# One transpose and two scaled copies for a pair's row maxima, in place of two transposes and one copy

### Which function is being tuned?

```python
q = (x @ wq.T).reshape(B, L, NH, HD)              # 128 tokens, 16 heads of 16
k = (memory_tokens @ wk.T).reshape(B, M, NH, HD)  # 2048 keys
v = (memory_tokens @ wv.T).reshape(B, M, NH, HD)
attn = jnp.einsum('blhd,bmhd->bhlm', q, k) * scale
attn = jnp.where(memory_mask[:, None, None, :], attn, -jnp.inf)
attn = jax.nn.softmax(attn, axis=-1)
attn = jnp.nan_to_num(attn, nan=0.0)
out = jnp.einsum('bhlm,bmhd->blhd', attn, v).reshape(B, L, C)
```

### Which lines change?

Each head of a pair gets a key row of its own for its maximum, so the stacks have 99 rows. VectorE writes the two maxima into columns 96 and 97 of one tile of 98 columns, and one transpose turns them into rows 96 and 97. ScalarE copies both rows once for each head, with a scale for each row taken from the constants: -1 for the head's own row and 0 for the other's.

```diff
-ONES_ROW, MASK_ROW = ROWS, ROWS + 1
-KROWS = ROWS + 2
+MAX_ROW, MASK_ROW = ROWS, ROWS + 2
+KROWS = ROWS + 3
...
-    c[ONES_ROW, C_KS], c[ONES_ROW, C_KB] = 0.0, 1.0
+    for j in range(2):
+        c[MAX_ROW + j, C_KS], c[MAX_ROW + j, C_KB] = 0.0, 1.0
+        c[MAX_ROW + j, C_M0 + j] = -1.0
...
-        part_max, row_max = sb("part_max", [P, NPIECE]), sb("row_max", [P, 2, ONES_ROW + 1])
+        part_max, row_max = sb("part_max", [P, NPIECE]), sb("row_max", [P, MASK_ROW])
...
-            load(mask_u8[ONES_ROW:MASK_ROW + 1, :], mask2, "mask")
+            load(mask_u8[MAX_ROW:KROWS, :], mask3, "mask")
...
                 act.wait_ge(mx_turned, p + 1)
-                nc.scalar.activation(qstack[ONES_ROW:ONES_ROW + 1, p, :, :],
-                                     ps[ONES_ROW:ONES_ROW + 1, max_bank(p), 0:2 * T].rearrange("o (j t) -> o j t", j=2),
-                                     ACT.Copy, scale=-1.0).then_inc(mx_kept, 1)
+                rows = slice(MAX_ROW, MASK_ROW)
+                for j in range(2):
+                    nc.scalar.activation(qstack[rows, p, j, :], ps[rows, max_bank(p), 0:T], ACT.Copy,
+                                         scale=cs[rows, C_M0 + j:C_M0 + j + 1]).then_inc(mx_kept, 1)
...
-                r = slice(ONES_ROW, KROWS)
+                r = slice(MAX_ROW, KROWS)
...
-            link(nc.gpsimd.memset(qstack[ONES_ROW:KROWS, :, :, :].bitcast(F32), 1.0))
-            nc.gpsimd.memset(qstack[ONES_ROW:ONES_ROW + 1, :, :, :].bitcast(F32), 0.0).then_inc(q_rows, 1)
+            link(nc.gpsimd.memset(qstack[MAX_ROW:KROWS, :, :, :].bitcast(F32), 1.0))
+            nc.gpsimd.memset(qstack[MAX_ROW:MASK_ROW, :, :, :].bitcast(F32), 0.0).then_inc(q_rows, 1)
...
-                for j in range(2):
-                    last = nc.tensor.transpose(ps[0:ONES_ROW + 1, max_bank(p), j * T:(j + 1) * T], row_max[:, j, :],
-                                               ident)
-                last.then_inc(mx_turned, 1)
+                nc.tensor.transpose(ps[0:MASK_ROW, max_bank(p), 0:T], row_max[:], ident).then_inc(mx_turned, 1)
...
-                    pe.wait_ge(mx_kept, p + 1)
+                    pe.wait_ge(mx_kept, 2 * p + 2)
...
-                    nc.vector.tensor_scalar(row_max[:, j, ONES_ROW:ONES_ROW + 1], part_max[:, a - 1:a], part_max[:, a:a + 1],
+                    nc.vector.tensor_scalar(row_max[:, MAX_ROW + j:MAX_ROW + j + 1], part_max[:, a - 1:a], part_max[:, a:a + 1],
                                             FLOOR, ALU.max, ALU.max).then_inc(rowmax, 1)
```

More of the change, by code:

```diff
@@ L86, in constants, with perceiver_layer @@
     return c
-def perceiver_layer(nc, x, ctxT, mask2, cst, norm_w, wk, wv, wqg, wo, wqkv, wo2, bo, lams, wr, wgu, wdn, out):
+def perceiver_layer(nc, x, ctxT, mask3, cst, norm_w, wk, wv, wqg, wo, wqkv, wo2, bo, lams, wr, wgu, wdn, out):
     with ExitStack() as ctx:
@@ L1205 @@
         "ctxT": _turned(a["ctx_2048"][0]),
-        "mask2": np.broadcast_to(a["mask_BxS2_bk0"], (2, S)),
+        "mask3": np.broadcast_to(a["mask_BxS2_bk0"], (3, S)),
         "cst": constants(),
```

### Where does the old version spend its time?

One profiled execution on the slowest core, in us unless ns is written; L12 is line 12 of the kernel. 1 busy time (PEld: TensorE's weight loads), 2 busy tenths in 40 slices (PEclk: granted clock), 3 DMA queues, 4 the chain that ended last, 5 costly groups with the idle time before them and its releaser, 6 DMA issues.

```text
span 170.3 us, 3373 instructions
## 1 busy us (share of the span) xinstructions
PE 160.3 (94%) x1344; PEld 133.0 (78%) x1344; DVE 109.6 (64%) x191; ACT 88.6 (52%) x158; POOL 115.9 (68%) x79
## 2 busy tenths in 40 slices
PE   7799999989999999999979999997998999999993
PEld 7677799978878888888767873496796888888883
DVE  2489498787996888887023659889445455344442
ACT  3276544347867777777766064050181395444440
POOL 1237999519800699999999599968920069999800
PEclk9999999999999999999999999999999999999999
DMA  5980069899999999006008400000290696000000
GB/s 165 329 305 3 4 123 192 183 212 217 206 231 206 394 412 416 35 0 250 0 4 323 169 8 0 0 0 0 67 425 4 179 329 233 0 4 0 0 0 31
DMA packets 6435, 24.10 MB, mean 142 GB/s; under 512 B 1298, under 2 KB 1810, under 8 KB 4628
## 3 DMA queue, kind: packets, MB, share of 16 engines
q1 hardware_dynamic: 5876, 22.84, 43.6%
q10 hardware_dynamic: 544, 1.05, 1.8%
HBM read 17.47 MB, written 0.13 MB: 103 GB/s over the span
## 4 chain that ended last, share of the span: by engine, by line
PE 73%; DVE 10%; DMA 6%; POOL 4%; ACT 3%; issue 2%; DVEq 0%; POOLq 0%; ACTq 0%
PE ps L575 28%; PE ps L675 9%; PE ps L689 8%; PE ps L648 7%; PE ps L874 7%; PE ps L792 4%; DVE part_max L982 4%; DMA ctx_raw<-in_ctxT 3%; PE ps L812 3%; DMA gate_up<-in_wgu 3%; PE ps L858 2%; POOL gate_up_lo L503 1%; PE ps L725 1%; POOL prod L527 1%; ACT gate_up_hi L364 1%
## 5 line engine op out<-in xcount | busy, mean ns | idle before, releaser
L982 DVE TENSOR_REDUCE part_max<-ps 128x1 f32<-128x1024 f32 x32 | 37.9, 1218 | 8.8 <-PE ps L648 8.7
L354 ACT ACTIVATE probs<-ps 128x512 f32<-128x512 f32 x64 | 35.3, 596 | 13.8 <-PE ps L675 13.6
L503 POOL TENSOR_TENSOR gate_up_lo<-gate_up,gate_up_hi 128x1024 fp32r<-128x1024 f32 x16 | 37.8, 2386 | 0.3
L508 POOL TENSOR_TENSOR down_lo<-down,down_hi 128x1024 fp32r<-128x1024 f32 x8 | 19.0, 2401 | 10.2 <-DVE th L1170 9.8
L689 PE MATMUL ps<-probs,vals 128*32 128x128 f32 x512 | 17.7, 276 | 0.0
L1169 DVE SCALAR_TENSOR_TENSOR th<-th,ps 128x512 f32<-128x512 f32 x8 | 5.5, 688 | 16.2 <-ACT th L419 16.2
L689 PEld LDWEIGHTS ps<-probs,vals 128*32 128x32 f32 x512 | 12.9, 109 | 2.4
L629 PE MATMUL ps<-cs 128*128 128x128 f32 x114 | 14.7, 276 | 0.0
L629 PEld LDWEIGHTS ps<-cs 128*128 128x128 f32 x114 | 13.8, 192 | 0.7 <-issue 0.7
L419 ACT ACTIVATE th<-ps,half_rstd 128x512 f32<-128x512 f32 x8 | 5.5, 688 | 16.0 <-PE ps L575 16.0
L460 POOL TENSOR_SCALAR kstack_b<-mask_u,cs 2x2048 fp32r<-2x2048 uint8 x4 | 8.2, 2058 | 5.8 <-PE ps L575 5.5
(11 more groups left out here) (193 smaller groups left out, 348.7 us busy)
## 6 DMA issues: line engine op xcount, KB each, us to landing
gate_up<-in_wgu SPq DMA_DIRECT2D x8, 1024.0 KB, 6.7
down<-in_wdn SPq DMA_DIRECT2D x8, 512.0 KB, 4.2
kstack_a<-k_hi SPq DMA_DIRECT2D x8, 256.0 KB, 4.4
kstack_b<-k_hi SPq DMA_DIRECT2D x8, 256.0 KB, 5.2
ctx_raw<-in_ctxT ACTq DMA_DIRECT2D x2, 512.0 KB, 6.5
ctx_raw<-in_ctxT SPq DMA_DIRECT2D x2, 512.0 KB, 8.1
kstack_a<-k_lo SPq DMA_DIRECT2D x4, 256.0 KB, 4.8
kstack_b<-k_lo SPq DMA_DIRECT2D x4, 256.0 KB, 4.9
```

The costliest lines, as they stand in the source:

```text
L354: nc.scalar.activation(probs[g % PT][:], ps[:, score_bank(g), :], ACT.Exp).then_inc(expd, 1)
L503: nc.gpsimd.tensor_tensor(gu_lo[e][:, kc, :], gu_w[e][:, kc, :], gu_hi[e][:, kc, :].bitcast(F32), ALU.subtract).then_inc(gu_lo_done, 1)
L508: nc.gpsimd.tensor_tensor(dn_lo[e][:], dn_w[e][:], dn_hi[e][:].bitcast(F32), ALU.subtract).then_inc(dn_lo_done, 1)
L982: nc.vector.tensor_reduce(part_max[:, a:a + 1], ps[:, 2 * (a % 2):2 * (a % 2) + 2, :], AX.XY, ALU.max).then_inc(piece_max, 1)
```

### How fast was the old version?

| | |
|---|---|
| median of 3 runs | 172.98 us (172.51 to 173.0) |
| the profiled execution's own time | 172.11 us |
| span of the profile | 170.3 us |
| busy: TensorE (PE), weight loads (PEld) | 160.3 us, 133.0 us |
| busy: VectorE (DVE), ScalarE (ACT), GpSimd (POOL) | 109.6, 88.6, 115.9 us |
| chain that ended last, by engine | PE 73%, DVE 10%, DMA 6%, POOL 4%, ACT 3% |
| granted TensorE clock | 1.0 of full speed |

### Faster or slower?

Run time stayed within half a per cent, up by 0.5%.

The changed kernel took 173.52 us (median of 20 runs, 172.59 to 175.47) and the kernel before 172.69 us (20 runs): a ratio of 1.005, interval 1.0028 to 1.0073. That is slower by 0.83 us, with 0.48 to 1.26 us inside the interval. Two runs of the changed kernel, 175.28 and 175.47 us, were in a slower state and are left out of the ratio. In the profiled executions the time went from 172.11 to 172.93 us and the span from 170.3 to 171.1 us.

A forecast was written before the change was run, and what follows sets the result against it. The prediction took ScalarE's chain to end last, or level with TensorE's, around each new pair. Seven times 0.2 us added 1.4 us to the time before, for a forecast of 174.3 us, range 172.8 to 175.5.

The forecast's parts named there:

- the transpose taken out buys nothing: Attention loop, each new pair: one transpose less is worth at most 0.16 us, nothing where ScalarE's chain ends last.
- a copy of 128 columns with a scale column is nearly as long as a plain one of 256: ScalarE's copies of the maxima: 0.27 us for 128 columns, perhaps 92 ns more with the column; plain 256 columns 0.38 us.
- The extra of 0.2 us a pair: ScalarE's two copies instead of one: 0.16 us more a pair, 0.35 with the column's price, less some overlap; 0.2 taken.
- seven pairs pay: Pairs 1 to 6 pay at the second score chunk, pair 7 at the copy itself; pair 0 hidden; 1.4 us.

### Why was the prediction right, and what of it was mis-sized?

**The cause.** The kernel got slower because ScalarE's one copy of a pair's maxima became two with a scale read from a column. The two take 0.61 us where the one took 0.38, and they lie in the chain that ends last behind each turn. (A turn is the transpose of a pair's maxima; every other round of the loop has one.) That chain is ScalarE's: an exponential, the copy, and the next exponential, which frees the score bank that TensorE needs. In all eight kernels, read at one turn each, TensorE's group of four score matmuls ended 0.55 to 0.56 us after that exponential, however many transposes there were and however long the copies took. With one plain copy in the otherwise changed kernel the time is that of before (172.37 us beside 172.5, ratio 0.9996). With the old rows and both transposes kept, and only the two scaled copies brought in, the loss is there in full (173.81 us beside 172.5, ratio 1.0096). Cutting the two copies into four costs 2%. In every one of these kernels two rounds got longer by what the pair's copies got longer, to within 0.02 us: by 0.04 us for copies that took 0.05 more (two plain ones), by 0.22 for 0.23 (two scaled ones), by 0.52 for 0.53 (four).

**That the transpose taken out buys nothing: right in the loop, not ahead of it.** It was put at 0.16 us at most, on TensorE's side of a tie that ScalarE's side decides. It does shorten its own round by 0.11 us, and TensorE then waits as much longer at the second two of the new pair's four score matmuls. With a second transpose put back into the changed kernel the two rounds still took 6.69 us. All the weight loads of the scores together waited 2.1 us for exponentials from 36 to 86 us into the kernel before, and 4.0 us in the changed one (us in total, times, longest):

```profile
PEld ps L675 <- ACT probs L354: 2.1, 9, 0.6
```

```profile
PEld ps L675 <- ACT probs L357: 4.0, 15, 0.9
```

The first pair's turn comes before the loop, among the value projections, and there TensorE itself is last: the chain that ended last runs through that turn, with 0.22 us before the change and 0.11 us after. Its rows before and after:

```profile
35.85 0.38 PE L657 MATMUL ps<-cs,row_max 128*97 128x128 f32 x2
```

```profile
35.26 0.27 PE L659 MATMUL ps<-cs,row_max 128*98 128x128 f32 x1
```

From that turn to the first score it was 2.04 us before (35.85 to 37.89) and 1.91 us after (35.26 to 37.17); with the second transpose put back it was 2.03 us (35.81 to 37.84). So the transpose taken out buys 0.13 us once in a run, which the prediction did not count.

**That a copy of 128 columns with a scale column is nearly as long as a plain one of 256: right.** The prediction read 92 ns for the column off two copies of 256 columns, 476 and 384 ns. Measured at 128 columns: 353 ns with the column and 262 ns without. The Trainium skill, page "ScalarE: Activation LUTs", section "What ACT_TABLE_LOAD costs", gives about 93 ns for each per-partition pointer operand and an overlap of about 93 ns between ACTIVATEs back to back. For the copies the runs agree with both: 91 ns, and two copies of 262 ns done in 0.43 us, so 0.09 us of overlap; between a copy and an exponential they show none (last section). By the Trainium skill's formula in the same section, 186 ns plus 0.833 ns a column, an estimate for 128 columns is 293 ns; here the measured 262 ns decides.

**The extra of 0.2 us a pair: right, a little low.** The copies took 0.23 us more. It lay between the two estimates, 0.16 (without the column's price) and 0.35 (without any overlap), because both the price and the overlap are there.

**That seven pairs pay: one too many.** The sum was seven pairs at 0.2 us, 1.4 us. From the first score to the last pair's first scores (the stretch) the profile shows 46.06 us for 44.71, 1.35 us more. That is 1.12 us for five pairs, 0.22 to 0.24 us each, and 0.21 us at the last pair, where TensorE waited for the copies 0.70 us instead of 0.38. That 1.4 lies so close to 1.35 is in part luck: one pair too many made up for a price a little too low. The first pair that turns inside the loop gives its loss back, since VectorE is last there: between two reductions it has the gate and some small products to do, and TensorE waits for it in both kernels. The kernel before, then the changed one:

```profile
47.76 0.63 PE L648 MATMUL ps<-kstack_a,qstack 98*128 98x512 f32 x2
48.55 0.72 PE L648 MATMUL ps<-kstack_a,qstack 98*128 98x512 f32 x2 [0.16 <-DVE part_max L982]
48.66 2.34 DVE L982 TENSOR_REDUCE part_max<-ps 128x1 f32<-128x1024 f32 x2
```

```profile
47.27 1.30 PE L651 MATMUL ps<-kstack_a,qstack 99*128 99x512 f32 x4
47.83 0.30 PEld L651 LDWEIGHTS ps<-kstack_a,qstack 99*128 99x128 f32 x2 [0.37 <-DVE part_max L982]
47.94 2.35 DVE L982 TENSOR_REDUCE part_max<-ps 128x1 f32<-128x1024 f32 x2
```

Before, the four max matmuls come in two halves, the second at 48.55 after a wait for the reduction. In the changed kernel TensorE arrives later, counted from its first score (the first score was 0.72 us earlier, this group only 0.49), and waits less for the same reduction. VectorE keeps its own pace: its next reductions start at 48.66 and 47.94 us, 0.72 us apart as the first scores were, and the next turn stood at 49.58 us before and stands at 48.88 us after.

**The total, and what stays open.** The forecast of 174.3 us lies 0.78 us above the measured 173.52. Of that, 0.29 us comes from the time it started from, 172.98 us as the median of three runs, where 20 runs gave 172.69. For the rest, the forecast put the loss at 1.3 us and the timed runs gave 0.83 us (0.48 to 1.26) and, on another chip, a ratio of 1.0055 (1.0033 to 1.0077, at most 1.33 us). The stretch lost 1.35 us in both profiles of the changed kernel, and the first pair's turn gave 0.13 us back, which leaves 1.22 us, near the upper end of both intervals but inside them. Behind the stretch all eight profiles, those of the experiments with them, took 87.7 to 87.9 us. So if another 0.3 to 0.4 us is won back, it is won ahead of the first pair's turn. The first score began at 37.17 and 37.05 us in the changed kernel and at 37.89 us before, but at 36.99 to 38.22 us in other kernels with the same new layout and at 38.49 and 39.62 us in two with the old one. One profile of a kernel can't tell whether the layout moves it; one plain copy in the new layout, which would show such a gain by itself, ran at 0.9996 (0.9967 to 1.0024). Whether there is such a gain stays open.

### What carries over to other kernels?

Before merging work on the busy engine, look at which engine's step ends last behind it: a transpose that TensorE no longer does is worth nothing where its next matmul waits for ScalarE anyway, and worth its 0.13 us where TensorE itself is last. More than half of a small ScalarE copy is fixed cost here (262 ns for 128 columns, 377 ns for 256, so by estimate about 147 ns whatever the size), and a scale from a column cost 91 ns more, so splitting one into two with their own scales added 0.23 us at a place where 0.05 us already showed. Where two engines are level, price the change by the longer of the two chains, not by the sum of what is taken away and added.

### What did the hardware show that was not expected?

Two exponentials next to each other overlap (two of 596 ns in 1.09 us, so by 0.10), and so do two copies, but a copy and an exponential next to each other did not: in the kernel before the copy of 377 ns starts 0.03 us after the exponential ahead of it has ended, and the next exponential 0.02 us after the copy. The exponential ahead of the copy, and two in a row:

```profile
55.99 0.60 ACT L354 ACTIVATE probs<-ps 128x512 f32<-128x512 f32 x1 [0.31 <-PE ps L675]
...
57.95 1.09 ACT L354 ACTIVATE probs<-ps 128x512 f32<-128x512 f32 x2 [0.33 <-PE ps L675]
```

The first one is done at 56.59, the copy runs from 56.62 to 57.00 and the next exponential starts at 57.02; the transposes that the copy reads were through at 56.46. In the changed kernel it is the same: exponential to 62.81, copies from 62.83 to 63.44, exponential from 63.47, and the transpose was through at 62.56. So, as an estimate from these figures, a copy between two exponentials whose inputs are ready costs its own 0.38 us, the two gaps of 0.05 us together and the lost overlap of 0.10, about 0.53 us; no kernel without the copy was run. Whether it is the change of function or the other operands that keeps them apart was not tried.
